# A graph network whose sorted table is ordered by chunks and summed inside the main loop

## The chip, the cores and the metric

One core of a Trainium2 chip. The metric is the device time of one execution in microseconds. Engines are named as in the profile: PE is TensorE (PEld its weight loads), DVE is VectorE, ACT is ScalarE, POOL is GpSimd, SP is SyncE. A name such as SPq or POOLq is the queue of instructions of that engine.

## What is computed

12500 nodes of 16 features, 400000 edges sorted by `dst`; `src` is random. Two convolutions that share their edges (called layers 0 and 1), each followed by a mean over the edges of every `src` node and a batch norm, then a residual and a layer norm; then a relational layer (layer 2). Cut to what matters:

```python
# layer 0
w = relu(edge_attr @ w1 + b1) @ w2 + b2          # per edge, 16x16 and 16x4
x = node_attr[dst]
msg_s = einsum('ei,eij->ej', x, wa) * inv
msg_v = einsum('ei,eij,ec->ejc', x, wb, sh1) * inv   # sh1: the edge's direction
out = segment_sum(concat([msg_s, msg_v]), src) / count
# batch norm -> s0, v0;  layer 1 likewise with s0[dst], v0[dst] -> node1
x = layernorm(x + node1)
# layer 2: a relational convolution with attention, summed by dst; layernorm again
```

## The kernel before

**Tiling.** Edges go in groups of 640 (`GE`), five tiles of 128 (`G = 5`); there are 625 groups (`NG`), handled as 125 turns (`TURNS`) of five slots (`U = 5`). Every buffer that has an index `u` is a ring of five. Each engine runs its own program, and `pipelined` writes it: a list of (lag, step), where in slot n the step with lag k works on group n - k, in the order of the list. Waits are on counting semaphores (`need`).

**Main loop of layers 0 and 1, `conv_pass`.** SyncE's `load` brings the group's features (`feat` in layer 0, `hid` in layer 1), its `targets` and a `window` of 128 node rows, as far ahead as the rings allow. ScalarE's `find_reads` turns targets into a 0/1 matrix `reads`; TensorE's `read_window` fetches the edges' node rows with it, `take_rows` copies them out. In layer 0 TensorE's `hidden` makes the hidden features in two halves in two banks of `ps_in`, and ScalarE's `relu` stores them into `hid` (also written to `hidden1` for layer 1). `weights_first` and `weights_second` make the edge weights in `ps_w` (2 and 3 tiles), VectorE's `multiply_first`, `multiply_second` and `reduce` make the messages `msg`. The messages are split into three 16-bit parts, going to and fro between ScalarE (`high`, `middle`, `low`) and VectorE (`without_high`, `without_middle`). ScalarE's `address` makes `dest`, and GpSimd's `scatter` writes the rows with five indirect transfers per group to a table in memory (`sorted0`, `sorted1`), each row at its place in an order by bucket. A bucket is the column of the `src` node among 49 (`HALF`) of a lane's nodes. In layer 0 the place comes from running counts on TensorE (`rank` into `ps_rank`, begun with `starts_parts`) and VectorE (`find_member`, `pick_rank`, `place`).

**Sorted pass, `bucket_pass`.** After the main loop, 675 entries (`ENTRIES`): the 625 groups of the sorted table, and 50 (`FIX`) for groups in which a bucket begins. For each, SyncE's `load` reads the row number into a register (`entry_row`) and loads 640 rows (`got`); ScalarE's `relative` makes `code`; four tiles' 0/1 matrices `which` come from VectorE, the fifth from ScalarE (`measure`, `find_which`); TensorE makes sums in one of five banks of `ps_block` with ten matmuls, and VectorE's `add_block` adds them to the bucket's column of `table`. At the end the three parts are added into `tot`, which `node_stage` reads.

**Order of the steps in layer 0, main loop:**

```python
# SyncE:   (0, load), (2, store_hidden)
# TensorE: (1, weights_first), (0, hidden), (0, read_window), (1, weights_second), (1, rank)
# ScalarE: (6, low), (5, high), (0, find_reads), (1, relu), (1, take_rows), (5, address), (5, middle)
# VectorE: (3, vectors), (1, multiply_first), (4, without_middle), (1, multiply_second), (0, find_member),
#          (1, pick_rank), (3, without_high), (2, reduce), (1, place)
```

A preparation ahead of them counts the edges of each bucket and lane (`ps_count`, `counts`), makes the starts, and holds the edges' directions `rhat` on chip. Layer 2 uses another pass, `edge_pass`, with GpSimd's indirect gathers.

Of the kernel before, what the change touches and what calls it, by code (L numbers as in the profile page):

```python
# [19 lines left out]
FP32 = mybir.dt.float32  # L20
# [7 lines left out]
P = 128  # L28
# [27 lines left out]
ROW0, ROW1 = 48, 26  # L56
FIX = 50
ENTRIES = NG + FIX
SR, SC = 125, E // 125
KT = SC // P  # L60
CHUNK = 500
PROD = (0, 1, 2, 0, 1)
# [9 lines left out]
def pipelined(eng, steps, turns=TURNS):  # L72

    peeled = 1 + max((lag + U - 1) // U for lag, _ in steps)
    def turn_of(it):
        for u in range(U):
            for lag, step in steps:
                turn, slot = it + (u - lag) // U, (u - lag) % U  # L80
                if isinstance(turn, int) and turn < 0:
                    continue
                step(turn, slot)
    for it in range(peeled):
        turn_of(it)
    with eng.Fori(peeled, turns) as it:
        turn_of(it)
    for u in range(max(lag for lag, _ in steps)):
        for lag, step in steps:
            if lag > u:  # L90
                step(turns + (u - lag) // U, (u - lag) % U)


def build(nc, x, eaT, he, ev, indices, dst_cols, dst_first, meta, w1, b1, w2, bn0, bn1, ws, wa, basis, comp, out):
    ctx = ExitStack()
    with ctx:
# [37 lines left out]
        rel_flat = dram("rel_flat", [R * NS * NS])  # L134
        sorted0 = dram("sorted0", [E, ROW0])
# [24 lines left out]
        wa_rep = sb("wa_rep", [NS, 3, P])  # L160
        u_all = sb("u_all", [P, 3, NS])
        rel_parts = sb("rel_parts", [P, 3, (NS + 1) * NS], BF16)
        rhat = sb("rhat", [P, NT, 3])

        table_rows = rhat[:].rearrange("p t k -> p (t k)")[:, 0:BLK * F0].rearrange("p (b f) -> p b f", f=F0)
# [6 lines left out]
        keyed = sb("keyed", [P, 3 * NT + 1], U16)  # L172
        codes = keyed[:, 0:2 * NT].bitcast(FP32)
        bucket = keyed[:, 2 * NT:3 * NT].bitcast(BF16)
        starts = sb("starts", [P, HALF, G])
        starts_parts = sb("starts_parts", [P, 3, G, HALF], BF16)
# [21 lines left out]
        with ExitStack() as st:  # L198
# [7 lines left out]
            rest = sb("rest", [R, 2, (NS + 1) * NS], on=st)  # L206
            ev_sb = sb("ev_sb", [P, NT, 3], on=st)
# [5 lines left out]
            short_sb = keyed[:, 0:3 * NT].rearrange("p (k t) -> p k t", k=3)  # L213
# [18 lines left out]
            iotas = sem("iotas", st)  # L232
            zeroed = sem("zeroed", st)
# [12 lines left out]
            def _(sp):  # L246
# [20 lines left out]
                sp.wait_ge(shortened, 1)  # L267
                for k in range(3):
                    sp.dma_start(short[k:k + 1, :].rearrange("a (p c) -> (a p) c", p=P), short_sb[:, k, :]).then_inc(short_out, 16)
# [14 lines left out]
                sp.dma_start(sv_parts[NPAD:ROWS, :], no_parts).then_inc(x_out, 16)  # L284
                sp.wait_ge(short_out, 16 * 3)
# [3 lines left out]
            def _(pool):  # L289
# [7 lines left out]
                pool.wait_ge(shortened, 1)  # L297
# [3 lines left out]
            def _(dve):  # L301
# [24 lines left out]
                nc.vector.tensor_copy(short_sb, long_sb).then_inc(shortened, 1)  # L326
# [34 lines left out]
                nc.vector.tensor_tensor(rhat[:], ev_sb[:], inv.unsqueeze(2).broadcast_to([P, NT, 3]), ALU.mult)  # L361
# [26 lines left out]
        with ExitStack() as st:  # L388
# [9 lines left out]
            counts = sb("counts", [P, HALF, G], on=st)  # L398
            zeros_c = sb("zeros_c", [P, HALF * G], on=st)
            ends = sb("ends", [P, HALF, G], on=st)  # L400
            rest = sb("starts_rest", [P, 2, G, HALF], on=st)
            begin = sb("begin", [P, 1], on=st)
# [3 lines left out]
            fix = sb("fix", [P, 6, HALF], on=st)  # L406
            fix_i = sb("fix_i", [P, HALF], I32, on=st)
# [30 lines left out]
            def _(pe):  # L438
# [7 lines left out]
                for b in range(HALF):  # L446
                    pe.wait_ge(marked, b + 1)
                    need(pe, tally_taken, b - 1)
                    for c in range(0, NT, CHUNK):
                        width = min(CHUNK, NT - c)  # L450
                        mm = nc.tensor.matmul(ps_count[:, b % 2, 0:width], ones_bf[:], member[:, b % 2, c:c + width],
                                              start=c == 0, stop=c + CHUNK >= NT, skip_group_check=True)
                    mm.then_inc(tallied, 1)
                pe.wait_ge(starts_ready, 1)
                nc.tensor.matmul(ps_begin[0:HALF, 0:1], starts[0:1, :, 0], ones[0:1, 0:1], start=True, stop=True).then_inc(begin_out, 1)
# [7 lines left out]
            def _(dve):  # L463
# [27 lines left out]
                def tally(b):  # L491
                    dve.wait_ge(tallied, b + 1)
                    nc.vector.reduce_sum(counts[:, b, :], ps_count[:, b % 2, 0:CHUNK].rearrange("p (n g) -> p g n", g=G), AX.X
                                         ).then_inc(tally_taken, 1)
# [8 lines left out]
                flat = lambda a: a[:].rearrange("p b g -> p (b g)")  # L503
# [3 lines left out]
                by_lane = starts[:].rearrange("p b g -> p g b")  # L507
                chain(nc.vector.tensor_copy(starts_parts[:, 0], by_lane))
                chain(nc.vector.tensor_tensor(rest[:, 0], by_lane, starts_parts[:, 0], ALU.subtract))
                chain(nc.vector.tensor_copy(starts_parts[:, 1], rest[:, 0]))  # L510
                chain(nc.vector.tensor_tensor(rest[:, 1], rest[:, 0], starts_parts[:, 1], ALU.subtract))
                chain(nc.vector.tensor_copy(starts_parts[:, 2], rest[:, 1]))
# [1201 lines left out]
```

## Time and profile before

| what | us |
|---|---|
| three runs | 14317.32, 14317.55, 14322.03; median 14317.55 |
| profiled execution | 14324.86 (span 14323.1) |
| main loop of layer 0, first to last scatter | 329.6 to 4291.7 |
| sorted pass of layer 0 | about 4302 to 5270 |
| main loop of layer 1, first to last scatter | 5363.3 to 9313.3 |
| sorted pass of layer 1 | about 9324 to 10258 |
| layer 2 | 10327 to the end |

A row of the profile's groups gives the line, engine and operation, the tiles written and read, the count, the busy time, the mean duration of one, and the idle time of the engine just before it with what ended it. L numbers are lines of the kernel.

### The profile page before, as it was taken

To read this page: it belongs to the slowest core of one execution; us is meant where nothing else is said; L and a number is where in the kernel's file an instruction comes from. 1 tells how busy PE (TensorE), PEld (TensorE's weight loads), DVE (VectorE), ACT (ScalarE), POOL (GpSimd) and SP (SyncE) were. 2 spreads that over 40 slices of the span, in tenths; PEclk is the share of its full clock that TensorE was granted. 3 is DMA by queue.
4 is the path that set the end of the run, shared out by engine and by line. 5 is a ranking of instruction groups with operands and counts; after the bars stand their busy time and mean duration, and the time that the engine had idled before them with its cause. 6 is when DMAs were issued, how large, how long until landed. Compare 5 with 4: busy or idle time off the path is not lost. (4 is left out here: it accounts for less than half of the span.)

```text
span 14323.1 us, 300138 instructions
## 1 busy us (share of the span) xinstructions
PE 9932.2 (69%) x64617; PEld 5627.1 (39%) x64617; DVE 10557.3 (74%) x22678; ACT 6909.4 (48%) x19056; POOL 8993.1 (63%) x9389
## 2 busy tenths in 40 slices
PE   3877777777766657767677776634377777777776
PEld 1555555445444534444444444333233333333332
DVE  7888888888878876666666666677777777777776
ACT  1555555555547754444444444377533333333332
POOL 1777777777770007777777777700177777777775
PEclk9999999999985558887887888755588888888888
DMA  2333333333323323223222233212222222222221
GB/s 69 88 86 86 86 86 86 86 86 86 86 74 84 87 81 62 60 60 60 60 59 60 59 60 60 51 47 48 46 40 40 40 40 40 40 40 40 40 40 31
DMA packets 1249992, 889.34 MB, mean 62 GB/s; under 512 B 594579, under 2 KB 1157499, under 8 KB 1248651
## 3 DMA queue, kind: packets, MB, share of 16 engines
q1 hardware_dynamic: 949928, 744.04, 22.0%
q0 software_dynamic: 300000, 144.60, 5.8%
q8 instruction: 21, 0.34, 0.0%
q14 instruction: 43, 0.35, 0.0%
HBM read 682.18 MB, written 205.38 MB: 62 GB/s over the span
## 5 line engine op out<-in xcount | busy, mean ns | idle before, releaser
L709 POOL DMA_INDIRECT rows_2w<-x_tab,idx_2w x3125 | 2960.2, 947 | 1965.0 <-DMA types_2w<-short 1012.9
L1099 POOL DMA_INDIRECT sorted<-payload_0w,dest_0w x3125 | 3010.8, 963 | 985.4 <-issue 926.6
L1099 POOL DMA_INDIRECT sorted<-payload_1w,dest_1w x3125 | 2998.9, 960 | 977.0 <-issue 923.2
L1140 PE MATMUL ps_w_1w<-w_sb,hid_1w 128*128 128x320 f32 x6250 | 2558.2, 551 | 818.2 <-DVE prod_1w L1271 818.2
L1140 PE MATMUL ps_w_0w<-w_sb,hid_0w 128*128 128x320 f32 x6250 | 2086.3, 466 | 843.5 <-DVE prod_0w L1271 841.9
L758 PE MATMUL ps_w_2w<-rel_parts,onehot_2w 128*128 128x272 bf16 x9375 | 1923.7, 323 | 996.1 <-DVE prod_2w L953 932.5
L1140 PEld LDWEIGHTS ps_w_1w<-w_sb,hid_1w 128*128 128x128 f32 x6250 | 1354.7, 235 | 1667.6 <-DVE prod_1w L1271 1200.6
L1408 PE MATMUL ps_block_s<-got_s,which_s 128*128 128x85 bf16 (+1 forms) x13500 | 995.2, 244 | 1015.2 <-ACT which_s L1394 634.6
L819 ACT ACTIVATE in_window_2w<-distance_2w,ones 128x640 f32<-128x640 f32 x625 | 517.3, 828 | 2326.2 <-PE ps_sum_2w L774 2326.0
L1140 PEld LDWEIGHTS ps_w_0w<-w_sb,hid_0w 128*128 128x128 f32 x6250 | 1123.3, 196 | 1304.5 <-DVE prod_0w L1271 981.8
L953 DVE TENSOR_TENSOR prod_2w<-ps_w_2w,rows_2w 128x544 f32<-128x544 f32 x1250 | 1030.5, 861 | 613.3 <-DMA rows_2w<-x_tab,idx_2w 601.7
L758 PEld LDWEIGHTS ps_w_2w<-rel_parts,onehot_2w 128*128 128x128 bf16 x9375 | 725.3, 105 | 1897.4 <-DVE prod_2w L953 1074.1
L774 PE MATMUL ps_sum_2w<-in_window_2w,msg_2w 128*32 128x128 f32 x6250 | 1439.5, 318 | 5.0 <-DVE msg_2w L989 5.0
L1408 PEld LDWEIGHTS ps_block_s<-got_s,which_s 128*128 128x128 bf16 x13500 | 784.4, 128 | 1226.5 <-DVE table_s L1429 808.5
L1420 DVE TENSOR_SCALAR which_s<-span,code_s 128x256 bf16<-128x256 bf16 x5400 | 1176.4, 281 | 120.3 <-ACT code_s L1381 107.8
L1271 DVE TENSOR_TENSOR prod_0w<-ps_w_0w,rows_0w 128x640 f32<-128x640 f32 x1250 | 1233.5, 987 | 20.8 <-PE ps_w_0w L1140 20.3
L1271 DVE TENSOR_TENSOR prod_1w<-ps_w_1w,rows_1w 128x640 f32<-128x640 f32 x1250 | 1226.8, 982 | 3.0 <-PE ps_w_1w L1140 3.0
L1288 DVE TENSOR_REDUCE msg_0w<-prod_0w 128x100 f32<-128x1600 f32 x625 | 1132.0, 1811 | 0.0
L1288 DVE TENSOR_REDUCE msg_1w<-prod_1w 128x80 f32<-128x1600 f32 x625 | 1130.1, 1808 | 0.0
L814 ACT ACTIVATE distance_2w<-places,keyed 128x128 f32<-128x128 f32 x3125 | 981.2, 389 | 111.0 <-DVEq L872 30.0
L970 DVE TENSOR_REDUCE msg_2w<-prod_2w 128x85 f32<-128x1360 f32 x625 | 974.1, 1559 | 0.0
L1116 PE MATMUL ps_in_0w<-feat_0w,w_sb 128*96 128x320 f32 x2500 | 863.3, 472 | 3.7 <-DMA window_0w<-x_parts 3.7
(283 smaller groups left out, 12771.3 us busy)
## 6 DMA issues: line engine op xcount, KB each, us to landing
targets_0w<-short SPq DMA_DIRECT2D x625, 160.0 KB
targets_1w<-short SPq DMA_DIRECT2D x625, 160.0 KB
types_2w<-short SPq DMA_DIRECT2D x625, 160.0 KB
got_s<-sorted SPq DMA_DIRECT2D x675, 120.0 KB, 2.0
feat_0w<-eaT SPq DMA_DIRECT2D x625, 120.0 KB
hidden<-hid_0w SPq DMA_DIRECT2D x625, 120.0 KB
hid_1w<-hidden SPq DMA_DIRECT2D x625, 120.0 KB
sorted<-payload_0w,dest_0w POOLq DMA_INDIRECT x3125
```

Source lines behind the costliest of these rows:

```text
L709: nc.gpsimd.indirect_dma_start(out=rows[:, u, g, :], out_offset=None, in_=table, in_offset=bass.IndirectOffsetOnAxis(ap=idx[:, u, frm, g:g ...
L758: mm = nc.tensor.matmul(ps_w[:, g, 0:wcols], onehot[:, u, g * P:(g + 1) * P], rel_parts[:, k, :], start=k == 0, stop=k == 2)
L774: mm = nc.tensor.matmul(ps_sum[0:fw, u % 3, 0:P], msg[:, u, g, start:start + fw], in_window[:, u, g, :], start=g == 0, stop=g == G - 1)
L814: ins = nc.scalar.activation(distance[:, g * P:(g + 1) * P], places[:], ACT.Abs, bias=from_first[:, bass.ds(n * G + g, 1)], scale=-1.0)
L953: nc.vector.tensor_tensor(prod[:, PROD[u], g0:g1, :].rearrange("p g (j i) -> p g j i", i=ni), ps_w[:, g0:g1, 0:wcols].rearrange("p g (j i) ...
L970: nc.vector.reduce_sum(msg[:, u, :, 0:nj], prod[:, PROD[u]].rearrange("p g (j i) -> p g j i", i=ni), AX.X).then_inc(msg_ready if layer == ...
L1099: nc.gpsimd.indirect_dma_start(out=table, out_offset=bass.IndirectOffsetOnAxis(ap=dest[:, u, g:g + 1], axis=0), in_=payload[:, u, g, :], i ...
L1140: mm = nc.tensor.matmul(ps_w[:, g, 0:W], hid[:, u, g * P:(g + 1) * P], w2_sb[:, layer, :], start=True, stop=True)
L1271: nc.vector.tensor_tensor(prod[:, PROD[u], g0:g1, :].rearrange("p g (j i) -> p g j i", i=ni), ps_w[:, g0:g1, 0:W].rearrange("p g (j i) -> ...
L1288: nc.vector.reduce_sum(msg[:, u, :, 0:nj], prod[:, PROD[u]].rearrange("p g (j i) -> p g j i", i=ni), AX.X).then_inc(msg_ready if layer == ...
L1408: mm = nc.tensor.matmul(ps_block[:, u, h * ncols:(h + 1) * ncols], which[:, u, g, h * P:(h + 1) * P], got_parts[:, u, g, 0:ncols], start=g ...
L1420: ins = nc.vector.tensor_scalar(which[:, u, g, :], span[:], code[:, u, g:g + 1], None, ALU.is_equal)
```

## The change

The sorted order gets an outer key: the chunk of the main loop. There are five chunks (`CHUNKS`) of 25 turns (`CT`) or 125 groups (`CG`); within each the rows are ordered by bucket. A chunk is then complete once its own turns are scattered. Each chunk has 125 + 50 entries (`PER`), 875 in all, seven (`V`) per turn, shared over the five slots as 2, 1, 2, 1, 1 (`TAKEN`). The steps of the sorted pass join the main loop's lists with a lag of 28 turns (`OFFSET = CT + 3`), as `load_sorted`, `relative`, `measure`, `find_which`, `sum_block`, `add_block`; what is left over after turn 125 runs in the same pass with the main steps ended. `pipelined` writes a loop for each stretch in which the same steps are active. At each new chunk TensorE adds a row of `jump_parts` to the running counts.

PSUM has eight banks: `ps_in` goes from two banks to one in layer 0, so `hidden` and `relu` become two steps each; `ps_block` has one bank in layer 0 and two in layer 1. Rings of three (`RING`) replace several of five. The directions leave the chip's memory: `rhat` is written once to `ways`, and a small load (`way`) brings each group's. `sums` takes the place of `table` and `tot`. The counts in the preparation are made by chunk, in matmuls of 100 columns.

```diff
-    pipelined(sp, [(0, load)] + ([(2, store_hidden)] if layer == 0 else []))
+    def load_sorted(turn, u):
+        batch = turn * U + u
+        if u == 0:
+            for k in range(U):
+                need(sp, scattered[k], 16 * G * (turn + CT))
+        need(sp, block_sums, batch - U + 1)
+        sp.sem_inc(passed)
+        for v in TAKEN[u]:
+            row = sp.value_load(entry_row[0:1, bass.ds(turn * V + v, 1)], min_val=0, max_val=E - GE)
+            sp.dma_start(got[:, v]..., table[bass.ds(row, GE), :]...).then_inc(sorted_in[v], 16)
+    pipelined(sp, [(0, load)] + ([(2, store_hidden)] if layer == 0 else []) + [(OFFSET * U, load_sorted)],
+              over=OFFSET + TURNS - CT + 1)
 # load, per group
+    need(sp, msg_ready if layer == 0 else turned, n - U + 1)
+    sp.dma_start(way[:, u]..., ways[:, bass.ds(n * G * 3, G * 3)]).then_inc(in_ready[u], 16)
 # TensorE
-    def hidden(turn, u):
-        need(pe, hid_ready, n)
-        need(pe, rows_taken, n)
-        for c in range(2): ...
+    def hidden(turn, u, c):                      # hidden_first: c = 0, hidden_second: c = 1
+        need(pe, hid_ready, relus * n + c)       # relus = 2
+        need(pe, rows_taken, n + c)
+        nc.tensor.matmul(ps_in[0:DH, 0:GE // 2], w1_sb[:], feat[...]).then_inc(hid_mm, 1)
+    def sum_block(turn, u):
+        batch = turn * U + u
+        need(pe, block_added, batch - free_since[u])   # layer 0: 0; layer 1: (0, 2, 1, 1, 1)
+        for v in TAKEN[u]:
+            need(pe, sorted_in[v], 16 * (turn + 1))
+            need(pe, which_ready, turn * V + v + 1)
+            need(pe, which_act, turn * V + v + 1)
+            for h in range(2):
+                for g in range(G):
+                    mm = nc.tensor.matmul(ps_block[:, banks[u], at:at + ncols], which[...], got_parts[...])
+        mm.then_inc(block_sums, 1)
+    layer 0: [(1, weights_first), (0, hidden_first), (0, read_window), (1, weights_second), (0, hidden_second),
+              (1, rank), (OFFSET * U + 4, sum_block)]
+    layer 1: [(1, weights_first), (0, read_window), (1, weights_second), (OFFSET * U + 4, sum_block)]
 # ScalarE, after = OFFSET * U
+    layer 0: [(6, low), (5, high), (0, find_reads), (1, relu_first), (1, take_rows), (after + 2, relative),
+              (5, address), (after + 2, measure), (1, relu_second), (5, middle), (after + 3, find_which)]
+    layer 1: [(5, low), (4, high), (0, find_reads), (0, take_rows), (after + 2, relative), (4, address),
+              (after + 2, measure), (4, middle), (after + 3, find_which)]
 # VectorE
+    layer 0: [(after + 5, add_block), (3, vectors), (1, multiply_first), (4, without_middle), (after + 3, find_which),
+              (1, multiply_second), (0, find_member), (1, pick_rank), (3, without_high), (2, reduce), (1, place)]
+    layer 1: [(after + 5, add_block), (0, along_products), (3, without_middle), (0, along_sums), (1, reduce),
+              (0, multiply_first), (after + 3, find_which), (2, without_high), (0, multiply_second)]
 # preparation
+    sp.dma_start(ways, rhat[:]...).then_inc(ways_out, 16); sp.wait_ge(ways_out, 16)
-    for c in range(0, NT, CHUNK): ...            # 7 matmuls of up to 500 columns for each bucket
+    for c in range(CHUNKS):
+        for k in range(0, CG * G, TALLY): ...    # 35 matmuls of up to 100 columns for each bucket
```

## Rows read from the trace of the kernel before

**Rows 1.** The page's first part: busy time of each engine over the span
```profile
PE 9932.2 (69%) x64617; PEld 5627.1 (39%) x64617; DVE 10557.3 (74%) x22678; ACT 6909.4 (48%) x19056; POOL 8993.1 (63%) x9389
```

**Rows 2.** Busy time (instructions) per engine, four stretches; granted clock, DMA share, GB/s
```profile
500.00:1500.00 1000.00, 785.74 (x4894) 503.66 (x4895) 814.24 (x1422) 553.58 (x1579) 759.71 (x789) 0.95 0.32 86
4400.00:5270.00 870.00, 551.10 (x6121) 435.08 (x6120) 707.52 (x3058) 670.86 (x1832) 0.00 (x0) 0.50 0.32 86
6600.00:7600.00 1000.00, 705.09 (x3957) 408.68 (x3954) 668.94 (x1106) 437.43 (x1268) 758.95 (x792) 0.81 0.29 60
9340.00:10250.00 910.00, 380.32 (x6620) 298.57 (x6620) 725.89 (x3309) 726.40 (x1986) 0.00 (x0) 0.50 0.20 48
```

**Rows 3.** Who waited for whom: total us, times, longest; then the SP queue's own
```profile
POOL sorted L1099 <- issue: 1849.8, 6069, 0.3
...
SPq L1369 <- PE ps_block_s L1408: 5.5, 3, 4.7
```

**Rows 4.** The scatter's line: duration ns min/median/max, first and last start
```profile
L1099 POOL DMA_INDIRECT sorted<-payload_0w,dest_0w x3125: 954/959/1190, 329.6 to 4291.7; - x196
L1099 POOL DMA_INDIRECT sorted<-payload_1w,dest_1w x3125: 954/959/1034, 5363.3 to 9313.3; - x196
```

**Rows 5.** The line that loads sorted rows, and its time to landing
```profile
L1371 SPq DMA_DIRECT2D got_s<-sorted x1350: 332/338/376, 4302.1 to 10251.2; - x193
...
DMA to landing us min/median/max: 1.7/1.9/3.4
```

**Rows 6.** Timeline of layer 0's first group: start, us, engine, line
```profile
298.98 0.34 SPq L1067 DMA_DIRECT2D feat_0w<-eaT  x1
...
300.56 0.37 SPq L1072 DMA_DIRECT2D window_0w<-x_parts  x1
...
303.36 0.83 ACT L1177 ACTIVATE distance_0w<-targets_0w,minus_node 128x640 f32<-128x640 uint16 x1 [220.29 <-DMA window_0w<-x_parts]
...
305.17 0.83 ACT L1177 ACTIVATE distance_0w<-targets_0w,minus_node 128x640 f32<-128x640 uint16 x1
...
306.76 0.77 ACT L1190 ACTIVATE hid_0w<-ps_in_0w,b_sb 96x640 f32<-96x640 f32 x1
307.44 0.22 ACT L1197 ACTIVATE rows_0w<-ps_in_0w 128x80 f32<-128x80 f32 x1
```

**Rows 7.** Groups of instructions: count, busy us, mean ns, idle before them
```profile
L1420 DVE TENSOR_SCALAR which_s<-span,code_s 128x256 bf16<-128x256 bf16 x5400 | 1176.4, 281 | 120.3 <-ACT code_s L1381 107.8 <-issue 2.0 <-PE ps_block_s L1408 0.4
...
L1408 PE MATMUL ps_block_s<-got_s,which_s 128*128 128x85 bf16 (+1 forms) x13500 | 995.2, 244 | 1015.2 <-ACT which_s L1394 634.6 <-issue 210.8 <-DVE which_s L1420 151.5
...
L1116 PE MATMUL ps_in_0w<-feat_0w,w_sb 128*96 128x320 f32 x2500 | 863.3, 472 | 3.7 <-DMA window_0w<-x_parts 3.7
...
L1387 ACT ACTIVATE far_s<-span,code_s 128x256 f32<-128x256 bf16 x1350 | 664.7, 492 | 0.1
...
L1429 DVE TENSOR_TENSOR table_s<-ps_block_s,table_s 128x170 f32 (+1 forms) x1350 | 399.7, 296 | 248.8 <-issue 115.9 <-PE ps_block_s L1408 75.3 <-DVE table_s L1429 2.8
...
L1160 PE MATMUL ps_rank_0w<-member_0w,before 128*128 128x245 bf16 x625 | 168.8, 270 | 0.0
```

**Rows 8.** Timeline of VectorE in layer 1, two successive groups
```profile
5363.87 0.81 DVE L1271 TENSOR_TENSOR prod_1w<-ps_w_1w,rows_1w 128x640 f32<-128x640 f32 x1
...
5367.23 0.24 DVE L1309 TENSOR_TENSOR low_rest_1w<-rest_1w,payload_1w 128x80 f32<-128x80 f32 x1 [1.16 <-ACT payload_1w L1209]
...
5369.25 0.81 DVE L1271 TENSOR_TENSOR prod_1w<-ps_w_1w,rows_1w 128x640 f32<-128x640 f32 x1
```

**Rows 9.** Groups of the preparation, and its nearest large store, by landing time
```profile
L451 PE MATMUL ps_count<-member,ones_bf x343: 216/375/626, 199.1 to 277.8; 128*128 128x500 bf16 x147, 128*128 128x125 bf16 x25
...
sv_parts<-sv_split_n0w SPq DMA_DIRECT2D x1, 2352.0 KB, 10.3
```

**Rows 10.** Layer 2: VectorE's 16-bit compare, and the gather issued beside it
```profile
L913 DVE TENSOR_SCALAR onehot_2w<-types_2w,lane 128x640 bf16<-128x640 uint16 x625 | 253.5, 406 | 58.9 <-issue 53.6 <-DMA types_2w<-short 5.2
...
L709 POOL DMA_INDIRECT rows_2w<-x_tab,idx_2w x3125: 940/945/1106, 10327.2 to 14238.5; - x196
```

More of the change, by code:

```diff
@@ L649, in edge_pass @@
                 presets = 2 if conv else 1
[L650 removed]
+                loads = 4 - into_window
                 @block.sync
@@ L1156, in rank @@
                         need(pe, rank_read, n)
+                        if u == 0 and not (isinstance(n, int) and n == 0):
+                            row = pe.value_load(jump_row[0:1, bass.ds(turn, 1)], min_val=0, max_val=CHUNKS - 1)
+                            for k in range(3):
+                                nc.tensor.matmul(ps_rank[:, 0:G * HALF], eye_bf[:],
+                                                 jump_parts[:, bass.ds(row, 1), k, :].rearrange("p a b -> p (a b)"),
+                                                 start=False, stop=True, skip_group_check=True)
                         if not (isinstance(n, int) and n == 0):
@@ L1240, in _ @@
                     nc.vector.memset(payload[:], 0.0)
+                    nc.vector.memset(sums[:], 0.0)
                     if layer == 0:
@@ new lines, in add_block @@
+                    def add_block(turn, u):
+                        need(dve, block_sums, turn * U + u + 1)
+                        for v in TAKEN[u]:
+                            at = (v - TAKEN[u][0]) * 2 * ncols
+                            col = dve.value_load(entry_col[0:1, bass.ds(turn * V + v, 1)], min_val=0, max_val=HALF - 1)
+                            part = sums[:, :, bass.ds(col, 1), :].rearrange("p h b f -> p h (b f)")
+                            need(dve, entries_added, turn * V + v)
+                            ins = nc.vector.tensor_tensor(part, ps_block[:, banks[u], at:at + 2 * ncols].rearrange("p (h f) -> p h f", h=2),
+                                                          part, ALU.add).then_inc(entries_added, 1)
+                        need(dve, entries_added, turn * V + TAKEN[u][-1] + 1)
+                        dve.sem_inc(block_added)
@@ L1331, in _ @@
+                    after = OFFSET * U
                     if layer == 0:
[L1332 to L1336 removed]
@@ L1443, in node_semaphores @@
+                    nc.vector.drain()
+        def bucket_semaphores(layer, st):
+            return ([sem(f"sorted_in{v}_s{layer}", st) for v in range(V)],
+                    *(sem(f"{what}_s{layer}", st) for what in ("code_ready", "which_ready", "far_ready", "which_act",
+                                                               "block_sums", "block_added", "entries_added")))
         def node_semaphores(layer, st):
```

475 lines of the change are left out of this document (250 added, 225 removed).

## The prediction

> **What bounds the kernel now.** I read the page first: five engines between 39% and 74%, none full [rows 1]. Such an average hides stages, so next the busy time by stretch. A line of it gives the stretch, then PE, PEld, DVE, ACT and POOL, each with its number of instructions, then the granted clock [rows 2]. The first and third lines are the main loops of layers 0 and 1, the second and fourth the passes that sum the sorted table, in which POOL does nothing.
>
> The waits tell what sets each pace. In the main loops the scatter never waits for more than the 0.3 us of its own issue; that wait is noted 6069 times over 6250 transfers [rows 3]. Its 3125 starts cover 329.6 to 4291.7 us in layer 0 and 5363.3 to 9313.3 us in layer 1 [rows 4], 1.27 and 1.26 us each, five to a group: 6.34 and 6.32 us per group. **GpSimd's scatter bounds both main loops.** In the same stretch VectorE is busy 81% in layer 0 (5.2 us of a group) and 67% in layer 1 (4.2 us).
>
> In the sorted pass VectorE issues five instructions per entry, so 3058 and 3309 instructions are 612 entries in 870 us and 662 in 910 us [rows 2]: 1.42 and 1.38 us per entry, 960 and 928 us for the 675 entries of each layer. There SyncE's queue waited for sums 5.5 us in all [rows 3], while 1350 loads went out [rows 5]: the loader's own register reading and issuing sets that pace.
>
> **The change, part by part.** *Removed:* both passes, 960 + 928 = 1888 us, and the seam ahead of each, from the last scatter at 4291.7 to the first load at 4302.1 [rows 4, 5], about 10 us, 20 together.
>
> *Added after the main loops.* There are 875 entries now, 7 per turn. A chunk's sums start 28 turns after its own first turn, so 28 x 7 = 196 entries remain behind each main loop. Layer 1: 196 x 1.42 = 280 us. Layer 0 has one bank for the sums, so TensorE and VectorE alternate: between 1.42 and about 1.8 us (0.74 matmul, 0.3 add, 0.9 compare less overlap [rows 7]); I take 1.57, 308 us.
>
> *Work added inside, per group of 1.4 entries.* VectorE: four compares at 1176.4/5400 = 0.218 us and an add of 0.30 [rows 7], 1.17 us per entry, 1.63 per group. Added to 5.2 and 4.2 that is 6.8 and 5.9 us. If amounts alone decided, layer 1 would stay with the scatter and layer 0 would grow by half a microsecond. I do not think they decide; **two circles of waits do, each of which must be gone round once per group.**
>
> *Circle one, layer 0.* Follow the lags. Before a load of sorted rows SyncE waits for `block_sums` of five batches back, but TensorE does a batch's sums four slots after its load. So in slot s-1 SyncE stands until TensorE has finished slot s-2, and behind it in SyncE's order stands load(s) of the main loop; the five-deep lead of the loads shrinks to about one slot. ScalarE takes find_reads(s) before relu_first(s-1). And hidden_second(s-1), new with the single `ps_in` bank, needs relu_first(s-1) and take_rows(s-1), while sum_block stands last in the same slot s-1 of TensorE. That closes the circle from one sum_block to the next:
>
> - SyncE issues 1.4 sorted loads at the 1.42 us of [rows 2]: 2.0
> - load(s): 1.95 us from feat's issue to window's end (300.93 - 298.98) [rows 6], 0.5 for `way` (as one feat-to-targets step, estimated), 0.4 for registers in the loop (estimated): 2.9
> - from window's issue end to distance, 303.36 - 300.93: 2.4
> - find_reads, 306.76 - 305.17: 1.6
> - relu_first on half the columns (0.77 less about 0.3) and take_rows 0.22 [rows 6], less a little overlap, wake-ups added: 0.7
> - hidden_second, 863.3/1250 = 0.69, with its wake 0.8; two rank products at 0.27 [rows 7]: 1.3
> - sum_block, 14 matmuls at 995.2/13500 = 0.074: 1.0
>
> Sum 11.9; I take **12.0 us per group against 6.34**. Bounds: 11.2 if a wake costs nothing and the sums run at 0.04 us a matmul, their columns at double the clock of that stretch; 12.8 if the clock stays at its low level here too. PE is busy 79% at a granted 0.95 in layer 0, 71% at 0.81 in layer 1 and 0.50 in the sorted passes [rows 2]; with the loop spread over 12 us I expect 0.5 to 0.8.
>
> *Circle two, layer 1.* There hidden_second doesn't exist and the first circle is two slots long. But VectorE's compare comes after multiply_first(n-1) and TensorE's sum_block of that slot waits for it, ahead of weights_first(n) and read_window(n+1). Then come take_rows, `address` and `middle` on ScalarE, and VectorE's without_middle, along_sums, reduce(n-1) and multiply_first(n). The part of this circle that exists already takes 5369.25 - 5363.87 = 5.4 us, and VectorE is seen waiting 1.16 us for `middle` in it [rows 8]. Added to it: compares 1.4 x 0.87 = 1.2, wakes 0.1, sum_block 0.6 to 1.0, relative and measure (0.2 and 0.4 of issue for each entry; measure lasts 0.49 [rows 7]) 0.85. Sum 8.2 to 8.6, and 1.3 more at the low clock, where weights and window take twice as long. I take **8.9 us against 6.32**, bounds 8.1 and 9.8.
>
> The circles hold from the sixth sorted batch on: 625 - 145 = 480 groups of each layer. Before that the 6.3 us of the scatter stay. Cost: 480 x (12.0 - 6.34) = 2717 us and 480 x (8.9 - 6.32) = 1238 us. The cover that is gone is the loads' lead; what is late next is the scatter, which then idles.
>
> *Preparation.* `ways` is written out, 4688 KB, at the rate of 2352 KB in 10.3 us [rows 9] about 21 us, with nothing behind it to hide in. Counting uses 35 short matmuls instead of seven for each of 49 buckets, now 78.7/49 = 1.6 us [rows 9]: between nothing and 1.6 us more, I take 0.5, 25 us. Some 30 small vector operations and larger copies: 15 us, range 5 to 30. Together 60. `way` in place of `rhat`, the smaller rings, `sums` in place of `table` and `tot`: nothing, since their operations keep their sizes. Layer 2 is untouched.
>
> **Sum.** The profiled execution took 14324.9 us (span 14323.1), 7 more than the median of 14317.6. 14325 - 1888 - 20 + 308 + 280 + 2717 + 1238 + 60 = 17020; less 7 against the median, **17010 us**.
>
> **Two rules weighed.** The first step of a DMA's landing is the row's 2.4 us above. The Trainium skill, "DMA: Bandwidth & Descriptors", Anatomy of one DMA, puts it at 2.0 us plus bytes over 436e3; with that, circle one would be 0.4 us shorter and the sum about 190 us lower. The trace has 1.9 for sorted rows and 2.4 here [rows 5, 6]; I keep the row's.
>
> **The rivals.**
>
> *A. The amounts decide, faster.* If SyncE's wait is in fact met early and the compares slip into idle time, layer 0 runs at VectorE's 6.9 us and layer 1 at 6.4: 14318 - 1888 - 20 + 588 + 60 + 480 x (0.56 + 0.08) = 13365 us. For it: the busy shares. Against: the order of waits in the code. The point from which it decides: the change saves 1888 + 20 - 588 - 60 = 1260 us ahead of the circles, or 2.6 us for each of 480 groups; only if both layers' growth together stays under that does it end faster, and circle two alone would use it up.
>
> *B. Only circle one*, layer 1 at 6.4 because its sums or compares overlap: 17010 - 480 x 2.5 = 15810 us.
>
> *C. Only circle two*, layer 0 at 6.9: 17010 - 480 x 5.1 = 14560 us. It would need SyncE several slots ahead.
>
> *D. VectorE's fast compares hold GpSimd back.* If each keeps GpSimd out for its 0.28 us [rows 7], 5.6 of them add 1.57 us to a scatter-bound group: A's time plus about 480 x (1.0 + 1.5) = 14565 us. In layer 2 a like compare runs 0.41 us for 640 elements, and the gather keeps 945 ns in the median with 1106 at most [rows 10]: hardly a hold. The Trainium skill states this rule, in "Advanced Engine Details and Errata" with the table of performance modes: the second VectorE port is shared with GpSimd, and two-port instructions and GpSimd block each other.
>
> **Chances.** Forecast 0.62, B 0.16, C 0.05, D 0.04, A 0.11, no change 0.02 (a mixture that happens to cancel). What tells change from none here is 0.2%, 29 us. The forecast's own range: both bounds of the circles give -384 - 384 and +384 + 432, drain and preparation 100 more each way: 16150 to 17900 us. To leave out no more than two in ten I reach down to B: 15700 to 17900. Faster 0.12, same 0.02, slower 0.86.
>
> **What would show it.** A main loop of layer 0 near 890 us for 140 groups with the scatter at 1.27 us, then, once sorted loads begin, groups of 12 us, SyncE's queue waiting for ps_block's sums and ScalarE's distance waiting for DMA window in nearly each group, POOL waiting for payload. In layer 1 groups of 8 to 10 us, low_rest waiting for `middle`. About 300 us behind each main loop. A layer 0 that keeps 7 us per group would break circle one, a layer 1 at 6.4 circle two; the sum would be wrong above all by the clock, which enters each circle's TensorE part twice over.

## The result: 20% slower, and the profile after

The kernel after took 17167.9 us (median of four runs, 17155.1 to 17181.3), the kernel before 14317.4: a ratio of 1.199, with an interval of 1.197 to 1.201. The profiled execution took 17181.3 us. The forecast was 17010, 158 us or 0.9% too low.

The first part of the page of the kernel after, busy time over the span:

```profile
PE 10859.3 (63%) x70369; PEld 6329.3 (37%) x70370; DVE 10964.4 (64%) x24695; ACT 7288.6 (42%) x20881; POOL 9030.1 (53%) x9389
```

Against [rows 1] VectorE has 407 us more, ScalarE 379, GpSimd 37, and TensorE 927, with 9% more matmuls. The span has 2856 us more: idle time grew on every engine.

Where it lies is seen from two lines of the kernel after, the scatter's and the sorted load's (duration min/median/max in ns, first and last start in us):

```profile
L1185 POOL DMA_INDIRECT sorted<-payload_0w,dest_0w x3125: 952/959/1210, 375.3 to 7009.3; - x196
L1185 POOL DMA_INDIRECT sorted<-payload_1w,dest_1w x3125: 952/959/1201, 7528.2 to 12795.2; - x196
...
L1163 SPq DMA_DIRECT2D got_0w<-sorted x875: 332/337/397, 1264.0 to 7413.6; - x175
...
L1163 SPq DMA_DIRECT2D got_1w<-sorted x875: 332/338/347, 8346.3 to 13101.1; - x175
```

Against [rows 4] the main loop of layer 0 grew from 3962 to 6634 us and that of layer 1 from 3950 to 5267. A scatter itself takes what it took, 959 ns. Behind the last scatters there are still 404 and 306 us of sorted loads, and the first scatter comes 46 us later. By stage, then: +2672 and +1317 for the loops, +404 and +306 behind them, +46 ahead, -1908 for the passes and seams removed [rows 2, 4]: 2837 of the 2856 us. The stretches of the kernel after, with the columns of [rows 2]: first groups, middle of layer 0, its remainder, middle of layer 1:

```profile
500.00:1200.00 700.00, 542.99 (x3350) 327.10 (x3349) 545.62 (x958) 398.19 (x1168) 510.91 (x532) 0.97 0.32 84
2000.00:6900.00 4900.00, 3045.16 (x18881) 1988.04 (x18880) 2807.40 (x6622) 2085.49 (x6292) 2007.78 (x2069) 0.79 0.24 61
7010.00:7410.00 400.00, 151.64 (x1830) 129.84 (x1828) 215.93 (x914) 208.56 (x546) 0.30 (x1) 0.50 0.21 56
9000.00:12700.00 3700.00, 2210.87 (x15872) 1428.51 (x15873) 2289.38 (x5697) 1668.66 (x4960) 1968.59 (x2035) 0.76 0.26 53
```

**Layer 0, circle one.** The waits of the middle of layer 0, 2000 to 6900 us, and below them those of SyncE's queue there (us in total, times, longest):

```profile
ACT distance_0w L1291 <- DMA window_0w<-x_parts: 2674.9, 414, 8.9
POOL sorted L1185 <- ACT payload_0w L1335: 2380.5, 413, 8.5
...
DVE low_rest_0w L1454 <- ACT payload_0w L1330: 1997.3, 414, 7.3
PE ps_in_0w L1201 <- ACT rows_0w L1318: 1818.2, 414, 7.1
```
```profile
SPq L1160 <- PE ps_block_0w L1275: 2619.6, 414, 8.2
```

All five name 413 or 414 waits in 4900 us. What happens 414 times happens once per group, so a group takes 4900/414 = 11.84 us. SyncE stands 6.3 us of each group at the wait for `block_sums`, ScalarE 6.5 us for the window, TensorE's hidden_second 4.4 us for take_rows, GpSimd 5.75 us for the payload. When every engine waits once per group for another, and none is full, one round of waits is the likely pace; the experiments below test it. It can be followed in the timeline (start, duration, engine, line, tiles):

```profile
3999.80 0.36 PE L1275 MATMUL ps_block_0w<-got_0w,which_0w 128*128 128x85 bf16 x5
...
4001.06 0.34 SPq L1163 DMA_DIRECT2D got_0w<-sorted  x1
...
4002.14 0.34 SPq L1132 DMA_DIRECT2D way_0w<-ways  x1
...
4004.36 0.33 SPq L1139 DMA_DIRECT2D window_0w<-x_parts  x1
...
4007.68 0.83 ACT L1291 ACTIVATE distance_0w<-targets_0w,minus_node 128x640 bf16<-128x640 uint16 x1 [5.97 <-DMA window_0w<-x_parts]
...
4009.36 0.51 ACT L1305 ACTIVATE hid_0w<-ps_in_0w,b_sb 96x320 f32<-96x320 f32 x1
4009.77 0.22 ACT L1318 ACTIVATE rows_0w<-ps_in_0w 128x80 f32<-128x80 f32 x1
...
4010.08 1.09 PE L1201 MATMUL ps_in_0w<-feat_0w,w_sb 128*96 128x320 f32 x2 [2.50 <-ACT rows_0w L1318]
...
4011.38 1.64 PE L1275 MATMUL ps_block_0w<-got_0w,which_0w 128*128 128x85 bf16 x20
```

From the top: the sum of one slot ends at 4000.16; 0.9 us later the sorted load goes out, behind it way, feat, targets and window, until 4004.69; distance can start at 4007.68; then reads and the first half of relu, rows, the second half of hidden, two rank products, and the next sum, which ends at 4013.02. This round has two entries and took 12.9 us. Measured in the same way on 81 rounds of the middle of layer 0, the mean steps are:

| step | forecast | measured |
|---|---|---|
| sum's end to the issue of way | 2.0 | 2.17 |
| issue of way to window's end | 2.9 | 2.54 |
| window's end to distance | 2.4 | 2.22 |
| find_reads, to relu_first | 1.6 | 1.61 |
| relu_first and take_rows, to hidden_second | 0.7 | 0.73 |
| hidden_second and rank, to the sum | 1.3 | 1.48 |
| the sum | 1.0 | 1.10 |
| together | 11.9 | 11.86 |

All 413 rounds of that stretch give each step within 0.02 us of these means.

**Layer 1, circle two.** The waits of 9000 to 12700 us, and SyncE's:

```profile
DVE low_rest_1w L1454 <- ACT payload_1w L1330: 1289.3, 406, 5.3
...
PE ps_block_1w L1275 <- DVE which_1w L1481: 1019.1, 401, 4.2
ACT distance_1w L1291 <- DMA window_1w<-sv_parts: 819.7, 407, 3.6
...
PE ps_block_1w L1275 <- DVEq L1494: 470.3, 81, 6.6
```
```profile
SPq L1160 <- PE ps_block_1w L1275: 1675.3, 407, 6.6
```

407 waits in 3700 us are 9.09 us per group. One round of it in the timeline:

```profile
9999.75 0.82 DVE L1416 TENSOR_TENSOR prod_1w<-ps_w_1w,rows_1w 128x640 f32<-128x640 f32 x1
10000.48 0.87 DVE L1481 TENSOR_SCALAR which_1w<-span,code_1w 128x256 bf16<-128x256 bf16 x4
...
10001.49 0.56 PE L1275 MATMUL ps_block_1w<-got_1w,which_1w 128*128 128x48 bf16 x10 [2.93 <-DVE which_1w L1481]
...
10001.87 2.48 PE L1230 MATMUL ps_w_1w<-w_sb,hid_1w 128*128 128x320 f32 x4
...
10004.15 0.61 PE L1217 MATMUL ps_in_1w<-window_1w,reads_1w 128*128 128x32 bf16 x15
...
10004.87 0.30 ACT L1318 ACTIVATE rows_1w<-ps_in_1w 128x160 f32<-128x160 f32 x1 [2.25 <-PE ps_in_1w L1217]
...
10006.24 0.24 DVE L1454 TENSOR_TENSOR low_rest_1w<-rest_1w,payload_1w 128x80 f32<-128x80 f32 x1 [2.64 <-ACT payload_1w L1330]
...
10006.52 1.81 DVE L1433 TENSOR_REDUCE msg_1w<-prod_1w 128x80 f32<-128x1600 f32 x1
...
10008.25 0.82 DVE L1416 TENSOR_TENSOR prod_1w<-ps_w_1w,rows_1w 128x640 f32<-128x640 f32 x1
```

TensorE's sum waited 2.93 us for the compares, the weights and the window's reading come behind it, ScalarE's middle behind these, VectorE waited 2.64 us for that, and only then come the reduce and the next multiply: 8.5 us from one multiply to the next, 5.4 before [rows 8]. The last wait of the list, for VectorE's `sums`, was not in the forecast: 81 waits in 407 groups, one per turn of five, of 5.8 us each. It shows in the pace too. From one `reduce` of VectorE to the next the slot with that wait takes 11.43 us in the mean over 9000 to 12700 us, the other four 8.52.

### The profile page after: what moved, and what is told of

Its sections match the earlier page's. It is cut to its first block and busy times, and to the rows that moved or that the text cites. A ratio compares the mean times of both kernels' runs of the same rounds, so it can differ in the third digit from the quotient of the medians.

```text
span 17179.5 us, 331449 instructions
## 1 busy us (share of the span) xinstructions
PE 10859.3 (63%) x70369; PEld 6329.3 (37%) x70370; DVE 10964.4 (64%) x24695; ACT 7288.6 (42%) x20881; POOL 9030.1 (53%) x9389
## 5 line engine op out<-in xcount | busy, mean ns | idle before, releaser
L1230 PE MATMUL ps_w_1w<-w_sb,hid_1w 128*128 128x320 f32 x6250 | 2825.3, 599 | 214.4 <-DVE prod_1w L1416 214.4
L1201 PE MATMUL ps_in_0w<-feat_0w,w_sb 128*96 128x320 f32 x2500 | 1189.4, 566 | 2259.7 <-ACT rows_0w L1318 2255.8
L1230 PE MATMUL ps_w_0w<-w_sb,hid_0w 128*128 128x320 f32 x6250 | 2416.9, 525 | 86.8 <-ACT hid_0w L1305 75.8
L1291 ACT ACTIVATE distance_0w<-targets_0w,minus_node 128x640 bf16<-128x640 uint16 x625 | 517.2, 827 | 3599.1 <-DMA window_0w<-x_parts 3599.1
L1454 DVE TENSOR_TENSOR low_rest_0w<-rest_0w,payload_0w 128x140 f32<-128x140 f32 x625 | 190.3, 304 | 2519.9 <-ACT payload_0w L1330 2519.7
L1275 PE MATMUL ps_block_1w<-got_1w,which_1w 128*128 128x48 bf16 x8750 | 421.5, 202 | 1988.4 <-DVE which_1w L1481 1332.5
L1230 PEld LDWEIGHTS ps_w_0w<-w_sb,hid_0w 128*128 128x128 f32 x6250 | 1310.7, 229 | 529.7 <-issue 265.3
L1201 PEld LDWEIGHTS ps_in_0w<-feat_0w,w_sb 128*96 128x96 f32 x2500 | 464.8, 210 | 2743.0 <-issue 2675.2
L1454 DVE TENSOR_TENSOR low_rest_1w<-rest_1w,payload_1w 128x80 f32<-128x80 f32 x625 | 151.5, 242 | 1745.8 <-ACT payload_1w L1330 1745.3
L1275 PEld LDWEIGHTS ps_block_1w<-got_1w,which_1w 128*128 128x128 bf16 x8750 | 350.5, 108 | 2257.3 <-issue 2257.2
```

What stands on the lines that cost most here:

```text
L1201: nc.tensor.matmul(ps_in[0:DH, 0:GE // 2], w1_sb[:], feat[:, u, c * (GE // 2):(c + 1) * (GE // 2)], start=True, stop=True).then_inc(hid_mm, 1)
L1230: mm = nc.tensor.matmul(ps_w[:, g, 0:W], hid[:, u, g * P:(g + 1) * P], w2_sb[:, layer, :], start=True, stop=True)
L1275: mm = nc.tensor.matmul(ps_block[:, banks[u], at:at + ncols], which[:, v, g, h * P:(h + 1) * P], got_parts[:, v, g, 0:ncols], start=g == 0 ...
L1291: nc.scalar.activation(distance[:], targets[:, u, :], ACT.Abs, bias=minus_node[:, bass.ds(n, 1)]).then_inc(measured, 1)
```

## The experiments

The pace of a layer is taken in each from the same two rows as above, (last scatter - first sorted load) / 480 groups; the kernel after has 11.97 and 9.27 by that measure. It is 0.13 and 0.18 above the pace of the middle, in layer 0 since the first sorted load goes out some ten groups early (888.7 us after the first scatter, 135 groups at 6.58), and serves for comparing. Unless a line says otherwise, an edit is made to the kernel after. The kernel before took 14318.3 us beside the first four, 14338.7 beside the next four, 14316.3 beside the last two.

**1. The sorted loads two slots later on SyncE.** This opens circle one alone: the load waits for the sums of five batches back as before, and two slots later these are long done.

```diff
-    [(OFFSET * U, load_sorted)]
+    [(OFFSET * U + 2, load_sorted)]
```

> One number is changed: SyncE's load of sorted rows runs two slots later (lag OFFSET * U + 2), two slots from their sums instead of four, so that its wait for the sums of five batches back is for TensorE's slot s-3, not s-1. Circle theory: circle one becomes three slots long, layer 0 falls from about 12 us per group to VectorE's bound, 7 to 8; circle two stays, layer 1 keeps 8 to 9 us; sum 14700 to 15300 us. Rival, the single banks and the split hidden step slow layer 0: nothing moves, 17170 us. Rival, the low clock slows it: nothing moves.

15365.8 us, a ratio of 1.073 (1.071 to 1.075), 1802 less than after. Layer 0 went from 11.97 to 8.18 us per group, layer 1 stayed at 9.23. So circle one is what layer 0 pays, and it is no part of layer 1. It did not come down to VectorE's 6.9; it ended just above the expected band.

**2. The compare of layer 1 ahead of without_middle.** This shortens circle two alone.

```diff
-    [..., (0, along_products), (3, without_middle), ..., (0, multiply_first), (after + 3, find_which), ...]
+    [..., (0, along_products), (after + 3, find_which), (3, without_middle), ..., (0, multiply_first), ...]
```

> Only VectorE's order in layer 1: the compare (find_which) stands ahead of without_middle, in whose wait it fits, instead of behind multiply_first. Circle theory: TensorE's sums no longer wait for it; the one-slot circle falls to about 6.3 us, the two-slot circle through the loads to 6 to 7, so layer 1 goes from 9.2 to 6.6 to 7.5 us per group: 15900 to 16400 us. Layer 0 unchanged. Rival, the amount of work: VectorE does the same work, nothing moves, 17170 us.

16308.6 us, 1.139 (1.138 to 1.141), 859 less. Layer 1 fell to 7.67 us per group, just above the 6.6 to 7.5 expected. Layer 0 has 11.76, and its steps are untouched: some 100 of the 859 us are a difference between two builds of the same layer 0 (see 10). VectorE's compares, 5.6 x 0.22 = 1.2 us of a group, now fill time in which it waited for middle.

**3. Both.**

> Both edits together. Circle theory: layer 0 at 7 to 8 us per group, layer 1 at 6.4 to 6.8, sum 13600 to 14100 us, faster than the kernel before. Rival, one of the circles was only a symptom of the other: no better than the better of the two alone.

14593.9 us, 1.020 (1.018 to 1.021); 8.17 and 7.63 us. It saves 2574 of 2661 us, the sum of the two, and the 87 us between them are about what layer 0 had lost in 2 without an edit: two separate circles, one in each layer. But it missed its expectation by 500 us, in both layers (7 to 8 and 6.4 to 6.8 were expected; for layer 1 see 8). What is left of layer 0 stands in SyncE's queue, 2000 to 4800 us (343 groups):

```profile
SPq L1132 <- DVE msg_0w L1439: 846.9, 278, 4.6
```

L1132 is `way` at the head of the load: it waits until VectorE has used the way of five groups before, and feat, targets and window stand behind it. The forecast put way's price at its issue only.

**4. find_reads behind relu_first and take_rows.** The same circle, opened at another place: ScalarE answers TensorE first.

```diff
-    [(6, low), (5, high), (0, find_reads), (1, relu_first), (1, take_rows), ...]
+    [(6, low), (5, high), (1, relu_first), (1, take_rows), (0, find_reads), ...]
```

> Circle one is cut at another place: ScalarE's find_reads stands behind relu_first and take_rows in layer 0, SyncE's waits as they are. The circle then passes through relu_second and the next slot's weights and is two slots long, 17 to 18 us: about 8.7 us per group in layer 0, layer 1 unchanged, 15400 to 15900 us. If the loads' lead alone mattered, however ScalarE orders its steps: no change, 17170 us.

15714.8 us, 1.098 (1.096 to 1.099). Layer 0 has 9.03 us per group, layer 1 its 9.29. Opened at a second link, with SyncE's waits as they were, the circle gives time back too; so it is the round that costs, and not SyncE's place alone.

**5. No overlap at all.** The chunks, the 875 entries, the single banks and the split hidden stay; the sums run behind the main loop, as before.

```diff
-OFFSET = CT + 3
+OFFSET = TURNS + 2
-    need(sp, scattered[k], 16 * G * min(turn + CT, TURNS))
+    need(sp, scattered[k], 16 * G * TURNS)
-    pipelined(sp, ..., over=OFFSET + TURNS - CT + 1)
+    pipelined(sp, ..., over=None)
```

> All of the change except the overlap: the sorted steps begin only when the main loop's steps are over and every scatter has landed (OFFSET = TURNS + 2), 875 entries behind each main loop. Circle theory: no sorted load stands in SyncE's queue during a main loop, so the loops keep 6.6 us (layer 0, as the first 145 groups of the changed kernel) and 6.3 us per group; 875 entries at 2.06 and 1.56 us; in sum 15600 to 16000 us. Rival, the single ps_in bank and the split hidden step slow layer 0: its loop stays near 12 us per group, over 17500 us.

16004.3 us, 1.116 (1.114 to 1.118): some 1160 us less than with the overlap. Its scatters and sorted loads:

```profile
L1185 POOL DMA_INDIRECT sorted<-payload_0w,dest_0w x3125: 955/962/1190, 375.1 to 4493.8; - x196
L1185 POOL DMA_INDIRECT sorted<-payload_1w,dest_1w x3125: 955/962/1030, 6505.5 to 10460.8; - x196
...
L1163 SPq DMA_DIRECT2D got_0w<-sorted x875: 332/333/368, 4496.8 to 6392.6; - x175
...
L1163 SPq DMA_DIRECT2D got_1w<-sorted x875: 332/333/347, 10463.8 to 11920.2; - x175
```

The loops take 4119 and 3955 us, 6.59 and 6.33 per group: the halves of hidden, the single `ps_in` bank and the small rings together with way's load cost layer 0 at most 0.25 us per group and layer 1 nothing. The sums behind them take 1896 us for 875 entries, 2.17 each, with one bank, and 1456, 1.66 each, with two, against 1.42 and 1.38 with five banks [rows 2]; so the total came out 4 us above the expected band. With the sums inside, both loops lose more than their sums cost outside: 2515 and 1312 us for 679 entries each, which would take 1471 and 1130 us behind the loops.

**6. One small transfer more in each load**, a second copy of way, issued right behind it on SyncE into a tile that nobody reads.

```diff
-    loads = 4
+    loads = 5
     ...
+    sp.dma_start(way_again[:, u]..., ways[:, bass.ds(n * G * 3, G * 3)]).then_inc(in_ready[u], 16)
```

> A cost of circle one is raised by a known amount: SyncE's load issues one more small transfer of 60 bytes a partition (way again, into a tile that nobody reads), about 0.4 to 0.5 us of issue. Circle theory: layer 0 grows by that for each of 480 groups, 190 to 250 us; layer 1, whose two-slot circle through the loads nearly ties with circle two, by 0 to 120; sum 17350 to 17550 us. If SyncE's issue has slack (a queue that bounds nothing): within 30 us of 17168.

17505.6 us, 1.221 (1.219 to 1.223), 338 more than after. Layer 0 has 12.54 us per group, 0.57 more; layer 1 9.29, no more. A step of SyncE half a microsecond long (way's issue to window's end went from 2.54 to 3.04 us) is paid whole in layer 0, so SyncE's issues are on its circle, and not on that of layer 1.

**7. Both, and way as a step of its own** behind the load, with a semaphore of its own, made to the kernel of 3.

```diff
-    need(sp, msg_ready if layer == 0 else turned, n - U + 1)      # in load
-    sp.dma_start(way[:, u]..., ...).then_inc(in_ready[u], 16)
+    def load_way(turn, u):                                        # lag 2 in layer 0, lag 0 in layer 1
+        need(sp, msg_ready if layer == 0 else turned, n - U + 1)
+        sp.dma_start(way[:, u]..., ...).then_inc(way_in[u], 16)
     ...
 # VectorE, along_products (layer 1) and vectors (layer 0)
+        need(dve, way_in[u], 16 * (turn + 1))
```

> Both edits of the earlier pair, and the load of way with its wait for msg_ready taken out of the main load: a step of its own two slots later in layer 0, with its own semaphore. In the pair's trace SyncE waits for msg_0w ahead of nearly every load, 1574 us. If that wait set layer 0's 8.1 us per group, it falls to 7.2 to 7.6: 14150 to 14350 us. If it only took up time that SyncE had: 14590 us, no change.

**14079.4 us, 0.982 (0.980 to 0.984): 1.8% faster than the kernel before**, by the places of steps in three lists and one more array of semaphores, and 71 us below the expected band. Layer 0 has 7.19 us per group, layer 1 still 7.65. The middle of layer 0, and its scatter's row:

```profile
2000.00:4600.00 2600.00, 2093.91 (x16756) 1400.33 (x16754) 2469.05 (x5880) 1899.05 (x5589) 1798.05 (x1839) 0.97 0.39 103
```
```profile
L1189 POOL DMA_INDIRECT sorted<-payload_0w,dest_0w x3125: 953/962/1215, 374.4 to 4669.4; - x196
```

VectorE is busy 95% of layer 0 now: there the amounts decide at last, 6.8 us of VectorE in each group, as reckoned for rival A. The clock rose with the denser loop, from 0.79 to 0.97. And the scatter beside 5.6 more compares per group has a median of 962 ns, as in experiment 5, whose loops have none of them, and against 959 in [rows 4]: the compares do not hold GpSimd.

**8. Sooner adds in layer 1, sooner compare in layer 0**, made to the kernel of 7: add_block at `after + 4` ahead of multiply_first, against the wait for the bank.

```diff
 # VectorE, layer 1
-    [(after + 5, add_block), (0, along_products), ..., (1, reduce), (0, multiply_first), ...]
+    [(0, along_products), ..., (1, reduce), (after + 4, add_block), (0, multiply_first), ...]
 # VectorE, layer 0
-    [..., (1, multiply_first), (4, without_middle), (after + 3, find_which), ...]
+    [..., (1, multiply_first), (after + 3, find_which), (4, without_middle), ...]
```

> On top of the separate way: in layer 0 the compare ahead of without_middle; in layer 1 the add one slot sooner, ahead of multiply_first, because once per turn (slots 4 and 0 share bank 0) TensorE's sums waited 5.3 us for the add that stood behind VectorE's whole next slot. Theory: that wait goes, 1.06 us per group, layer 1 from 7.5 to 6.5 to 6.9 us; layer 0 gains 0 to 0.3: 13800 to 14100 us, faster than before. Rival, VectorE's amount of work (5.9 us and gaps) is layer 1's bound already: 14150 us or more.

14102.8 us, 0.984 (0.982 to 0.986), nothing gained; 7.17 and 7.68 us. TensorE's wait for the bank, 6800 to 9500 us, in the kernel of 7 and in this one:

```profile
PE ps_block_1w L1279 <- DVEq L1500: 354.8, 72, 5.0
```
```profile
PE ps_block_1w L1279 <- DVEq L1500: 197.2, 71, 3.1
```

It fell by 158 us and the loop did not get shorter; the time lies between the two that were expected, 3 us above the lower band. What held it is seen in VectorE's steps, in the kernel of 7 (`reduce`, multiply_first, and the next two `reduce`) and below them in this one:

```profile
7998.61 1.81 DVE L1438 TENSOR_REDUCE msg_1w<-prod_1w 128x80 f32<-128x1600 f32 x1
...
8000.33 0.81 DVE L1421 TENSOR_TENSOR prod_1w<-ps_w_1w,rows_1w 128x640 f32<-128x640 f32 x1
...
8008.52 1.81 DVE L1438 TENSOR_REDUCE msg_1w<-prod_1w 128x80 f32<-128x1600 f32 x1
...
8015.28 1.80 DVE L1438 TENSOR_REDUCE msg_1w<-prod_1w 128x80 f32<-128x1600 f32 x1
```
```profile
8006.75 1.81 DVE L1438 TENSOR_REDUCE msg_1w<-prod_1w 128x80 f32<-128x1600 f32 x1
...
8009.45 0.82 DVE L1421 TENSOR_TENSOR prod_1w<-ps_w_1w,rows_1w 128x640 f32<-128x640 f32 x1 [0.32 <-DVE sums_1w L1497]
```

In the kernel of 7 a group takes 9.9 us in the slot of the bank's wait and 6.92 in the mean of the other four (6800 to 9500 us), so that wait is worth about 0.6 us per group. Here the slots are alike, 7.33 to 7.76. But the add now stands between `reduce` and multiply_first, for which TensorE waits: from the start of the one to the start of the other it is 2.45 us in the mean, 1.73 in the kernel of 7, while the rest of the group fell from 5.78 to 5.10. **The bank's wait did hold layer 1 in one slot of five, and the edit put as much on all five slots as it took from one.**

**9. One bank of sums in layer 1 too.**

```diff
-    banks = ((0, 0, 0, 0, 0), (0, 1, 0, 1, 0))[layer]
-    free_since = ((0, 0, 0, 0, 0), (0, 2, 1, 1, 1))[layer]
+    banks = ((0, 0, 0, 0, 0), (0, 0, 0, 0, 0))[layer]
+    free_since = ((0, 0, 0, 0, 0), (0, 0, 0, 0, 0))[layer]
```

> The changed kernel with one bank for the sums in layer 1 too, so that every slot's sums, not one in five, wait for the add that stands at the head of VectorE's next slot. In the changed kernel's trace that wait is 5.8 us long, 81 times in 3700 us, and the compare's 2.5 us in the other slots. If the bank's wait adds to the round: up to 3.3 us more in four slots of five, layer 1 from 9.1 to as much as 11.7 us per group, 17168 + 500 to 1270 us. If it only stands in place of a wait that would be there anyway: under 17300 us. Layer 0 unchanged.

18001.8 us, 1.258 (1.256 to 1.260), 834 more; layer 1 at 11.08 us per group. The wait for VectorE's add, 9000 to 12700 us, once per group now:

```profile
PE ps_block_1w L1275 <- DVEq L1494: 1748.5, 339, 6.0
```

Four more slots of a turn wait for the bank, and a group costs 1.81 us more: 2.26 for each such slot. The kernel after has one such slot in five; if that one costs as much, the bank takes 2.26/5 = 0.45 of its 9.27 us, an estimate. The slots read above, 11.43 against 8.52, make it 2.91/5 = 0.58, a part of which is that this slot has two entries. Layer 0, untouched, has 11.80.

**10. Way alone apart**, the edit of 7 made to the kernel after.

> The changed kernel with the load of way alone taken out of the main load (own step, own semaphore), sorted loads and compare where they were: the mirror of the doubled way. Circle theory: one issue of about 0.5 us leaves circle one and no other wait takes its place, layer 0 falls by 200 to 280 us, layer 1 by 0 to 60, and the first 145 groups come back from 6.6 to 6.3 us (about 40 us): 16800 to 16950 us. If the wait for msg_ready had set layer 0's pace in the changed kernel as it did in the pair: well below 16700 us.

16767.9 us, 1.171 (1.170 to 1.173), 400 less, 32 beyond the near end of its band. Layer 0 has 11.24 us per group, 0.73 less than the kernel after. But the layer 0 of experiments 2 and 9, whose steps are those of the kernel after, has 11.76 and 11.80, so way's place is worth 0.52 to 0.56, one issue. In the mean over each middle the window's end to distance took 2.20 us in the kernel after, 2.07 in 2, 2.10 in 9 and 2.06 here; why the windows of the kernel after came later stays open. Against 2 and 9 the second way of experiment 6 costs 0.74 to 0.78: 0.50 is SyncE's issue, and hidden_second, rank and sum take 2.77 us against 2.51, at a granted clock of 0.77 against 0.79. The first groups, before any sorted load:

```profile
500.00:1100.00 600.00, 473.04 (x3003) 284.73 (x3002) 497.22 (x856) 356.71 (x1045) 455.16 (x476) 1.00 0.34 88
```

476 scatters in 600 us, 6.30 us per group; the kernel after has 532 in 700, 6.58. SyncE's wait in the kernel after, 400 to 1240 us:

```profile
SPq L1132 <- DVE msg_0w L1439: 375.9, 127, 3.9
```

Way at the head of the load, with its wait for `msg_0w`, costs a quarter of a microsecond even where no sums run.

## Why the prediction came out right, and which terms missed

The mechanism held in each layer: two circles, each opened by its own edits (1 and 4, 2), with savings that add (3), though circle two lacked a wait. Against the profiled execution the sum was 17020 and the chip took 17181, 161 us more. By its terms:

- **Passes and seams removed, 1908 us:** as reckoned.
- **Circle one, 12.0 against 6.34 (+2717 for layer 0):** the loop grew by 2672. The middle's pace was 11.84, 77 us less over 480 groups; load's issues (2.9, measured 2.54) and landing (2.4, 2.22) were put too high, sorted loads (2.0, 2.17) and hidden_second with rank (1.3, 1.48) too low. The 2.4 came from a single group; the median in the 81 rounds is 2.24. The Trainium skill, "DMA: Bandwidth & Descriptors", Anatomy of one DMA, states 2.0 us plus the bytes over 436e3, a fit for transfers that GpSimd issues, while these are SyncE's; for the window's 12 KB that makes an estimate of 2.03. The rounds lie about as near to it as to the row.
- **"Before that the 6.3 us of the scatter stay":** the first 145 groups took 6.58, 35 us in all. SyncE waits for `msg_ready` at way; I had that wait in the diff and gave it no price; it costs here, and once circle one is open it holds layer 0 (experiments 3, 7 and 10).
- **Circle two, 8.9 against 6.32 (+1238):** the loop grew by 1317, 79 more; the pace was 9.09. **Here a step failed: the circle has no term for the bank.** I counted compares and sums, not that two banks over five slots leave one slot per turn in which the sum waits for an add that stands at the head of VectorE's next slot. It is worth an estimated 0.45 to 0.6 us per group (experiments 8 and 9); the four slots without it took 8.52, which the terms' 8.2 to 8.6 cover without any addition. The number came near because I had added 0.3 to 0.7 to the terms for a low clock, and the bank's wait stood in its place: luck.
- **The remainders, 308 and 280 us:** 404 and 306, the term of the sum that was mis-sized. With one bank the remainder of layer 0 looks like this in the timeline of the kernel after:

```profile
7102.15 0.87 PE L1275 MATMUL ps_block_0w<-got_0w,which_0w 128*128 128x85 bf16 x10 [2.35 <-DVEq L1494]
...
7103.89 0.34 DVE L1491 TENSOR_TENSOR sums_0w<-ps_block_0w,sums_0w 128x170 f32 x1 [0.93 <-PE ps_block_0w L1275]
...
7104.52 0.88 PE L1275 MATMUL ps_block_0w<-got_0w,which_0w 128*128 128x85 bf16 x10 [1.50 <-DVEq L1494]
```

The sum starts after an add (it waited 2.35 us for it) and its matmuls end at 7103.02; VectorE's add starts at 7103.89, and 0.29 us after it ends the next sum starts: 2.37 us round, a half of it neither matmul nor add. Most of that half is in the code. `add_block` waits for the sums first and only then reads the bucket's column into a register:

```profile
L1488 DVEq TENSOR_LOAD <-entry_col x1750: 298/304/364, 1305.0 to 13112.0; - x195
```

With the register steps around this load VectorE's queue was at it from 7103.06 to 7103.84. I had 1.57 per entry, near the loader's pace, and 1.8 as the upper bound, from durations without this read and the two wake-ups. It is 404/196 = 2.06 per entry, and 2.17 over 875 entries in experiment 5.
- **Preparation, 60 us:** 46.

In all -45 + 79 + 96 + 26 - 14 = +142 us, and 19 that lie in no term: from the last sorted load to the next stage's first scatter or gather it is 15 us more than before behind layer 0, and 6 more behind layer 1. The number is better than its terms: the errors of circle one and of the preparation have the opposite sign to the others, and within circle one the steps put too high and too low nearly cancel.

**The rivals.** A (the amounts decide) failed for the reason given. Once the circles were open its number for layer 0 came true, 6.8 us of VectorE per group, and the kernel of 7 is below the old time; but that kernel is 714 us above A's 13365, as layer 1 has 7.65 us per group and not 6.4. B and C fell with experiments 2 and 1: each layer has its circle. D, that VectorE's compares hold GpSimd, is refuted for these compares and transfers by the scatter's 962 ns in experiment 7. The Trainium skill, "Advanced Engine Details and Errata", VectorE Performance Modes, states that VectorE's two-port instructions and GpSimd's block each other. That run shows no sign of it; whether these compares are two-port ones no run here shows. My clock, 0.5 to 0.8, was 0.79 and 0.76 in the middles and 0.50 in the remainders.

## What to carry to other kernels

When steps are merged into the loops of engines that run in order, add up the busy times last: first follow, for each new wait, what stands behind it on its engine and who waits for that, until the walk comes back, and count the slots that it spans. A walk that spans one slot is a pace, whatever the busy shares say; here it showed as a wait that occurs once per group on every engine at once, and two slots more of lag at one link, or another order at a second, opened it. A buffer cut from five to one or two needs a price of its own, the round from producer to consumer and back, with both wake-ups and with what the consumer's queue does between its wait and its instruction, in the loop and in what remains behind it. And a step that is moved ahead to end one wait has to be priced on the circle that it is moved onto (experiment 8).

## What the hardware showed that I had not expected

Between the end of window's issue and distance there were 2.24 us in the median of 81 rounds, 1.89 at least and 2.99 at most, in one loop. The granted clock followed the pace both ways: 0.97 in the first groups of layer 0, 0.79 once circle one held, 0.50 in the remainders, and 0.97 again in the middle of layer 0 in experiment 7, so a circle that is opened should pay back a little more than its own links; no run measured that part by itself. And a bank of sums costs less by itself than 2.17 us per entry against 1.66 suggests, as layer 0's entries have 85 columns and layer 1's 48: in the remainder of layer 1 an entry takes 306/196 = 1.56 us with two banks and 338/196 = 1.73 with one (experiment 9).
